# Rebuilt set-up of a fused conditional transformer block on one core

## The diff under test

The gains are loaded as one row, and PE spreads them over 128 partitions by a product with a row of ones, ahead of which stand 6 products of zeros and behind which 8; the other zero products go. SP waits for `id32`, the first part of `w_mod` and `wq_f` before it issues any other load, and the order behind the wait is new. The two `v` are cleared by POOL. DVE adds two blocks of `id32` to a small `hotc`, and one ScalarE operation makes all 40 one-hot rows from it. `id16` and the scaled gains are made after the bias rows. The groups of statistics are batch 0, 1 to 3, and 4 to 7; the last is made in iteration 0 and finished in iteration 1. The MLP's bias product moves to iteration 6, with ACT and DVE splitting its rows in place. `roots(0)` moves ahead of the copies of k and q in iteration 6, `transpose_z2(0)` behind `values(7, 1)`, and `exponentials(0, 1)` ahead of `roots(1)`. `parts_of` only changes the tiles of a branch that is taken where the gains are large.

```diff
-            sp.dma_start(gqk[:, 0, :], g_q.rearrange("(o c) -> o c", o=1).broadcast_to([P, HD])).then_inc(ld_g, 16)
-            sp.dma_start(gqk[:, 1, :], g_k.rearrange("(o c) -> o c", o=1).broadcast_to([P, HD])).then_inc(ld_g, 16)
+            sp.dma_start(gqk[:, 0, :], g_q.rearrange("(o c) -> o c", o=1)).then_inc(ld_g, 16)
+            sp.dma_start(gqk[:, 1, :], g_k.rearrange("(o c) -> o c", o=1)).then_inc(ld_g, 16)
...
-            sp.dma_start(xall[:, 1:3, :], x[1:3].rearrange("b (p i) c -> p b (i c)", i=I)).then_inc(ld_x1, 16)
+            sp.wait_ge(ld_id, 16)
+            sp.wait_ge(ld_wa, 32)
+            sp.wait_ge(ld_wq, 16 * 4)
             sp.dma_start(wm[0:HT, :, 2 * H:], w_mod[:, :, 2 * H:]).then_inc(ld_wb, 16)
+            sp.dma_start(xall[:, 1:4, :], x[1:4].rearrange("b (p i) c -> p b (i c)", i=I)).then_inc(ld_x1, 16)
+            sp.dma_start(xall[:, 4:, :], x[4:].rearrange("b (p i) c -> p b (i c)", i=I)).then_inc(ld_x2, 16)
+            sp.dma_start(b2_sb[:], b2.rearrange("(o c) -> o c", o=1).broadcast_to([B, H])).then_inc(ld_b2, 16)
             load_rows(sp, w1_f, w1, ld_w1)
-            sp.dma_start(xall[:, 3:, :], x[3:].rearrange("b (p i) c -> p b (i c)", i=I)).then_inc(ld_x2, 16)
-            sp.dma_start(b2_sb[:], b2.rearrange("(o c) -> o c", o=1).broadcast_to([B, H])).then_inc(ld_b2, 16)
...
-            pool.wait_ge(ld_id, 16)
-            nc.gpsimd.tensor_scalar(z3[BLOW:KQ, :, :], id32[BLOW:KQ, BLOW:KQ].unsqueeze(2).broadcast_to([B, B, N]), ONE, None,
-                                    ALU.mult).then_inc(pool_set.sem, 1)
-            pool.wait_ge(pool_set.sem, pool_set.after(0, "hot"))
+            for i in range(2):
+                if i == 0:
+                    pool.wait_ge(wm3_made, 2)
+                nc.gpsimd.memset(v[i][:], 0.0).then_inc(pool_set.sem, 1)
...
-                pool.wait_ge(bm_out, 2)
                 pool.wait_ge(w1_t_made, 1)
-                nc.gpsimd.tensor_copy(w1_3[BROW:KQ, :], bm_f[BROW:KQ, :]).then_inc(bm_parts.sem, 1)
-                pool.wait_ge(bm_parts.sem, bm_parts.after(0, "hi"))
-                nc.gpsimd.tensor_tensor(w1_3[BLOW:KQ, :], bm_f[BLOW:KQ, :], w1_3[BLOW:KQ, :], ALU.subtract).then_inc(bm_parts.sem, 1)
-                pool.wait_ge(bm_parts.sem, bm_parts.after(0, "lo"))
...
-                    if n == 0:
+                    if n == 1:
...
-            act.wait_ge(ld_id, 16)
-            nc.scalar.activation(z3[BROW:BLOW, :, :], id32[BROW:BLOW, BROW:BROW + B].unsqueeze(2).broadcast_to([BLOW - BROW, B, N]),
-                                 ACT.Copy, scale=ONE).then_inc(hot_high, 1)
+            act.wait_ge(set_dve.sem, set_dve.after(0, "hotc"))
+            nc.scalar.activation(z3[BROW:KQ, :, :], hotc[BROW:KQ, :].unsqueeze(2).broadcast_to([NS, B, N]), ACT.Copy, scale=ONE
+                                 ).then_inc(hot_set, 1)
...
+            act.wait_ge(set_dve.sem, set_dve.after(0, "a13"))
+            act.wait_ge(pool_set.sem, pool_set.after(0, "z3"))
+            z_high(0, prep)
...
-            act.wait_ge(pool_set.sem, pool_set.after(0, "z3"))
-            z_high(0, prep)
             squares(0, prep)
...
-                act.wait_ge(set_pe.sem, set_pe.after(0, f"bm{f}"))
-                nc.scalar.activation(bm_f[BROW:KQ, f * MLP // 2:(f + 1) * MLP // 2], ps_s[BROW:KQ, 2 + f, 0:MLP // 2],
-                                     ACT.Copy, scale=1.0 / ONE).then_inc(bm_out, 1)
             act.wait_ge(set_dve.sem, set_dve.after(0, "escale"))
...
 
                 if n:
                     exponentials(n, 0)
+                if n == 1:
+                    x_roots(rest_stats)
                 if n + 1 < B:
                     roots(n + 1, prep)
-                exponentials(n, 1)
+                if n:
+                    exponentials(n, 1)
                 if n + 1 < B:
...
-                if n == 0:
-                    x_roots(rest_stats)
...
+                elif n == B - 2:
+                    bias_high()
+
+            def bias_high():
+
+                for f in range(2):
+                    act.wait_ge(set_pe.sem, set_pe.after(0, f"bm{f}"))
+                    nc.scalar.activation(w1_3[BROW:KQ, f * MLP // 2:(f + 1) * MLP // 2], ps_x[BROW:KQ, f, 0:MLP // 2],
+                                         ACT.Copy, scale=1.0 / ONE).then_inc(bm_high, 1)
...
             exponentials(0, 0)
             squares(1, prep)
+            exponentials(0, 1)
...
+            nc.vector.memset(one_row[:], 1.0).then_inc(cleared.sem, 1)
...
-            for i in range(2):
-                nc.vector.memset(v[i][:], 0.0).then_inc(cleared.sem, 1)
-            dve.wait_ge(ld_g, 32)
...
+            dve.wait_ge(set_pe.sem, set_pe.after(0, "g"))
+            gains_in = ps_x[:, 0, 0:2 * HD]
+            nc.vector.tensor_copy(gall[:], gains_in).then_inc(D.sem, 1)
+            done("gall")
+            nc.vector.tensor_tensor(gp[:], gall[:, 0:HD], gall[:, HD:], ALU.mult).then_inc(D.sem, 1)
...
+            nc.vector.tensor_tensor(hotc[BROW:KQ, :], id32[BROW:KQ, BROW:BROW + B], id32[BROW:KQ, BLOW:BLOW + B], ALU.add
+                                    ).then_inc(D.sem, 1)
...
-            nc.vector.tensor_copy(id16[:], id32[:]).then_inc(D.sem, 1)
-            nc.vector.tensor_scalar(gsafe[:], gmax[:], 1e-30, None, ALU.max).then_inc(D.sem, 1)
...
-            nc.vector.tensor_scalar(escale[:], gsafe[:], 1.0 / (3.0 * QS * QS), None, ALU.mult).then_inc(D.sem, 1)
...
+            z_low(0, prep)
...
+            nc.vector.tensor_copy(id16[:], id32[:]).then_inc(D.sem, 1)
+            nc.vector.tensor_scalar(gsafe[:], gmax[:], 1e-30, None, ALU.max).then_inc(D.sem, 1)
...
+            nc.vector.tensor_scalar(escale[:], gsafe[:], 1.0 / (3.0 * QS * QS), None, ALU.mult).then_inc(D.sem, 1)
...
-            z_low(0, prep)
-            bias_rows(D.sem, D.after(0, "bqh"))
             dve.wait_ge(ld_x1, 16)
             x_stats(next_stats)
...
-            dve.wait_ge(ld_x2, 16)
-            x_stats(rest_stats)
-            x_aggregate(rest_stats)
...
-                    if n == 0:
+                    if n == 1:
                         x_newton(rest_stats)
...
+                    if n == B - 2:
+                        roots(0)
...
+                if n == 0:
+                    dve.wait_ge(ld_x2, 16)
+                    x_stats(rest_stats)
+                    x_aggregate(rest_stats)
...
+                elif n == B - 2:
+                    bias_low()
+
+            def bias_low():
+
+                for f in range(2):
+                    cols = slice(f * MLP // 2, (f + 1) * MLP // 2)
+                    dve.wait_ge(bm_high, f + 1)
+                    nc.vector.scalar_tensor_tensor(w1_3[BLOW:KQ, cols], ps_x[BLOW:KQ, f, 0:MLP // 2], 1.0 / ONE, w1_3[BLOW:KQ, cols],
+                                                   ALU.mult, ALU.subtract).then_inc(bm_low, 1)
...
-                if n == B - 2:
-                    roots(0)
...
-            warm(ps_x[:, 1, :], 20)
+            warm(ps_x[:, 1, :], 6)
+            pe.wait_ge(ld_g, 32)
+            pe.wait_ge(cleared.sem, cleared.after(0, "ones"))
+            mm = nc.tensor.matmul(ps_x[:, 0, 0:2 * HD], one_row[:], gqk[:].rearrange("p t d -> p (t d)"), start=True, stop=True)
+            mm.then_inc(set_pe.sem, 1)
+            warm(ps_x[:, 1, :], 8)
...
-            pe.wait_ge(pool_set.sem, pool_set.after(0, "hot"))
-            pe.wait_ge(hot_high, 1)
+            pe.wait_ge(hot_set, 1)
...
             pe.wait_ge(set_dve.sem, set_dve.after(0, "id16"))
-            warm(ps_o[:, 1, :], 8)
             transpose_k(0, prep)
-            pe.wait_ge(ld_w1, 16 * 4)
-            pe.wait_ge(late_dve.sem, late_dve.after(0, "sh23"))
-            for f in range(2):
-                shifted(ps_s[BROW:KQ, 2 + f, 0:MLP // 2], sh2, sh23, w1_f, slice(f * MLP // 2, (f + 1) * MLP // 2))
             transpose_q(0, prep)
-            warm(ps_o[:, 1, :], 4)
...
+                if k == 0:
+                    pe.wait_ge(bm_low, 2)
...
-                elif n == B - 1:
-                    transpose_z2(0)
...
+                if n == B - 1:
+                    transpose_z2(0)
...
+                elif n == B - 2:
+                    pe.wait_ge(prep.dve.sem, prep.dve.after(n + 1, "qT"))
+                    pe.wait_ge(ld_w1, 16 * 4)
+                    pe.wait_ge(late_dve.sem, late_dve.after(0, "sh23"))
+                    for f in range(2):
+                        shifted(ps_x[BROW:KQ, f, 0:MLP // 2], sh2, sh23, w1_f, slice(f * MLP // 2, (f + 1) * MLP // 2))
...
-            pe.wait_ge(bm_out, 2)
```

More of the change, by code:

```diff
@@ L118, in build @@
         sh23 = sb("sh23", [R3 + 1, 2, SLOT])
-        gqk = sb("gqk", [P, 2, HD])
+        gqk = sb("gqk", [1, 2, HD])
+        one_row = sb("one_row", [1, P])
+        hotc = sb("hotc", [KQ, B])
+        gall = sb("gall", [P, 2 * HD])
         gp = sb("gp", [P, HD])
@@ L141, in build @@
         w1_3 = sb("w1_3", [KQ, MLP], F16)
-        bm_f = sb("bm_f", [KQ, MLP])
         w2_sb = sb("w2_sb", [P, NF, H])
```

(36 more changed lines are left out.)

47 lines of the change are left out of this document (23 added, 24 removed).

## What the kernel has to compute

```python
mod = silu(c) @ w_mod + b_mod
sh_msa, sc_msa, g_msa, sh_mlp, sc_mlp, g_mlp = split(mod, 6)
xn = ln(x) * (1 + sc_msa) + sh_msa
q, k, v = heads(xn @ w_qkv + b_qkv)
q, k = ln(q) * g_q, ln(k) * g_k          # over the 9 numbers of a head
o = softmax(q @ k.T / 3) @ v
x = x + g_msa * (o @ w_proj + b_proj)
xn2 = ln(x) * (1 + sc_mlp) + sh_mlp
out = x + g_mlp * (gelu(xn2 @ w1 + b1) @ w2 + b2)
```

## The kernel as it stood

| | |
|---|---|
| median of 3 executions (lowest to highest) | 189.44 us (188.81 to 190.48) |
| the profiled execution, and its span from first to last instruction | 188.64 us, 186.8 us |
| busy in the span: PE, ACT, DVE, POOL | 87%, 56%, 63%, 39% |
| mean granted clock of PE | 0.912 |
| `id32` (64 KB) issued at, lands after | 3.58 us, 8.70 us |
| KB of other loads: `wq_f` (four on ACT's queue), `wm` first and second, x of 1 and 2, x of the rest | 182.2 + 81.0 + 33.8 + 1.7, 162 and 324, 288, 720 |

### Profiler output for the unedited kernel

How to read it: one execution, slowest core, us unless ns; L and a number is a source line. 1 busy time by engine, 2 the same in 40 slices (tenths; PEclk the granted TensorE clock), 3 DMA queues, 4 the chain that set the end, 5 groups by cost and what they waited for, 6 DMA issues and landing times.

```text
span 186.8 us, 3791 instructions
## 1 busy us (share of the span) xinstructions
PE 163.4 (87%) x1428; PEld 86.4 (46%) x1428; DVE 118.4 (63%) x310; ACT 104.0 (56%) x161; POOL 72.3 (39%) x107
## 2 busy tenths in 40 slices
PE   7431796994899999999999999996999999999892
PEld 2131144342333435454444545443437858677482
DVE  6439868563845969889797898975642635124111
ACT  2130212237838978899888897883975053260500
POOL 3049307060494714509053132539695860000000
PEclk9965558897569999999999999999999999999997
DMA  2762000005620000000000000000000010100101
...
DMA packets 5527, 6.15 MB, mean 33 GB/s; under 512 B 936, under 2 KB 5186, under 8 KB 5508
## 3 DMA queue, kind: packets, MB, share of 16 engines
...
...
## 4 chain that ended last, share of the span: by engine, by line
PE 58%; DVE 20%; ACT 7%; DMA 5%; issue 5%; POOL 3%; SPq 1%; DVEq 0%; ACTq 0%; POOLq 0%
PE ps_o L1288 14%; PE ps_o L1234 10%; PE ps_s L1270 8%; PE ps_s L1214 5%; DMA id<-in_ident 5%; PE ps_x L1136 4%; ACT pT L613 4%; PE ps_o L1243 3%; DVE nt L1353 2%; PE ps_x L1123 2%; DVE kst L823 2%; POOL z L477 2%; PE ps_x L1129 2%; PE ps_x L1125 2%; PE ps_x L1124 2%
## 5 line engine op out<-in xcount | busy, mean ns | idle before, releaser
L613 ACT ACTIVATE pT<-ps_s 128x1024 f32<-128x1024 f32 x64 | 63.3, 1020 | 13.8 <-PE ps_s L1214 8.3
L1234 PE MATMUL ps_o<-pT,v 128*32 128x256 f32 x512 | 39.9, 407 | 0.5 <-ACT pT L613 0.3
L1214 PE MATMUL ps_s<-qT,kT 32*128 32x256 f16 x256 | 25.3, 281 | 2.9 <-ACT pT L613 2.6
L1288 PE MATMUL ps_o<-w_sb,hT 128*128 128x144 f32 (+1 forms) x160 | 25.8, 304 | 0.5 <-ACT hT L663 0.5
L1288 PEld LDWEIGHTS ps_o<-w_sb,hT 128*128 128x128 f32 (+1 forms) x160 | 21.2, 188 | 4.8 <-ACT hT L663 0.7
L663 ACT ACTIVATE hT<-ps_s 128x512 f32<-128x512 f32 (+1 forms) x20 | 11.0, 555 | 20.7 <-PE ps_s L1270 20.7
L400 POOL TENSOR_TENSOR qg<-qn,gbc 128x288 f32<-128x288 f32 x8 | 7.5, 934 | 38.4 <-DVE qn L808 27.9
L1234 PEld LDWEIGHTS ps_o<-pT,v 128*32 128x32 f32 x512 | 12.0, 111 | 15.0 <-issue 8.3
L1214 PEld LDWEIGHTS ps_s<-qT,kT 32*128 32x128 f16 x256 | 7.4, 93 | 24.2 <-issue 12.7
L368 POOL TENSOR_SCALAR z<-xall,mv,rstd 128x144 f32<-128x144 f32 x14 | 14.4, 1035 | 6.5 <-DVE rstd L1357 6.5
L477 POOL TENSOR_SCALAR z<-xall,mv,rstd 128x144 f32<-128x144 f32 x16 | 13.4, 853 | 6.6 <-DVE rstd L1357 6.6
...
## 6 DMA issues: line engine op xcount, KB each, us to landing
...
wq_f<-in_w_qkv ACTq DMA_DIRECT2D x1, 182.2 KB
```

The lines of the kernel that those rows point to most:

```text
L613: nc.scalar.activation(pT[(n * U + u) % NP][:].rearrange("p g n -> p (g n)"), ps_s[:, 2 * (u % 2):2 * (u % 2) + 2, :].rearrange("p a n -> ...
L1214: mm = nc.tensor.matmul(ps_s[:, 2 * (u % 2) + a, half * N:(half + 1) * N], kT[n % 2][rows, j, i * P:(i + 1) * P], qT[n % 2][rows, j, :], s ...
L1234: mm = nc.tensor.matmul(ps_o[SLOT * g:SLOT * (g + 1), n % 2, jj * N:(jj + 1) * N], v[n % 2][:, at:at + SLOT], pT[(n * U + u) % NP][:, g, : ...
L1288: mm = nc.tensor.matmul(ps_o[:, n, i * H:(i + 1) * H], hT[k % 2][own, f, at:at + P], w2_sb[own, f, :], start=(f == 0), stop=(f == NF - 1))
```

## On the chip

Run time went down by 6.7%.

The changed kernel takes 176.37 us (median of ten executions, 176.00 to 177.59), the kernel before 189.34 (ten, 188.11 to 193.19). The ratio is 0.9335, with a 95% interval of 0.9303 to 0.9366. The forecast was 177.5 with a range of 173.0 to 182.5. Three of the ten before, 191.87 to 193.19, are over 1.5% above the fastest of them; such executions stand in the medians here, but in none of the ratios. The profiled execution of after has a span of 174.7 us against 186.8, so 12.1 us are to be explained.

The account below looks back on a forecast made before the run. Some 40 us of set-up, with its chain of waits, and one slow iteration were taken as open to the change. The terms sum to -11.95: profiled 188.64 us becomes 176.7, median 189.44 becomes 177.5, range 173 to 182.5.

Parts of the forecast that it names:

- (a): Set-up loads: the identity lands as late as before because its engines work off `wq_f` first; 180.3 us, chance 0.24.
- (c): Iterations 0 and 1: PE stays at 1.2 GHz because 18 zero products are gone; slower, 192.1 us, chance 0.03.
- the faster case: Set-up and iteration 0: identity at 8.1 us and iteration 0 at 2.4 GHz; 172.4 us, chance 0.07.
- DVE's chain: Set-up, identity's landing to PE's bias product: without POOL's one-hot operation DVE's small steps shorten; net gain 4.5 us (3.9 to 5.0).
- the back of the set-up: Ahead of `ssum`: `id16`, the gains and two more tiles of statistics now stand there; cost 0.65 us (0 to 0.8).
- Loads: Start of set-up: with other loads held back the identity lands at 9.5 us; gain 2.8 us (0 to 4.2).
- rival (b)'s second form: DVE's chain in set-up: the clears of `v` take POOL's place in full; 182 us, chance 0.09 for (b) whole.
- `ssum` to q's copy: Late set-up: zero products and the MLP's bias product leave, so q's copy ends at 35.9 instead of 39.52; gain 3.6 us.
- Iteration 0: First attention iteration: the exponential no longer waits behind `roots(1)` and ten tiles of statistics; 2.6 us off 17.9.
- Iteration 1: Second attention iteration: it gets the last group's roots, small steps on DVE and ACT; cost 0.7 us (0 to 1).
- Tail: End of attention: moved bias product costs 2.4 us, reordered `roots(0)` and `transpose_z2(0)` offset it; +0.2 (-1.0 to +1.5).
- "sure" gain from the zeros: Set-up chain on PE: zero products cost 2.73 us, called sure, against a clock loss that hangs on the gaps left.

## Afterwards

### Why the prediction was right, and where it was not

The total was right: the span fell by 12.1 us where the sum has 11.95, and rivals (a) and (c) fell. But the sum is closer than its terms, and that is luck: the landing came 1.4 us better than forecast, at the 8.0 of the faster case, and DVE's chain and the back of the set-up 0.7 and 0.8 worse.

*Loads, -2.8 (bound -4.2).* Measured -4.24, of which 0.33 by the earlier issue: the term was too small, and its reason was wrong. The forecast put the loss on the loads that are now held back and kept the broadcast reads for the far end of the range. The runs show the reverse: from issue to landing the hold is worth 0.8 us with single rows and 1.8 with broadcasts, the single rows 3.1 without the hold and 2.1 with it. That `wq_f` goes over about three engines fits: from 5 to 8 us after keeps 0.21 of 16 engines busy at 75 GB/s. The Trainium skill says that the count of engines follows from the access pattern's slowest dimension that isn't 1 ("DMA: Bandwidth & Descriptors", section "Rules for kernel authors"); the largest load of `wq_f` has three chunks outermost, and the row agrees. That the identity's last parts wait on those three engines was argued and not tried.

*DVE's chain, -4.5 (-3.9 to -5.0).* Measured -3.77, just outside. POOL's one-hot operation cost what was said: its removal alone shortens this stretch by 4.28 us, and the time by 2.1% (ratio 0.9788). The term that was mis-sized is the clears of `v`, 0.5 taken and 1.3 measured, above its bound of 1.1; rival (b)'s second form is true by that much. The two steps' own time was taken 0.2 too short (0.4 for 0.62), and what leaves between them and the head means 0.4 too small (0.63 for 1.03, as the copy of `z` is short again). The rule of the Trainium skill ("SBUF — State Buffer", section "Who interferes with whom"), that a step with two SBUF inputs runs free beside an operation that only writes and a step in a two-port mode waits, fits both here: beside the clears newton takes 0.16, standardising 1.92 instead of 0.62.

*Back of the set-up, +0.65 (0 to 0.8).* Measured +1.46. The count of the moved instructions was near (1.65 for 1.35), but the test of the flag was not counted at all: 1.14 us in which the engine shows nothing. Before, the same test left DVE idle for 0.58 us ahead of `z_low(0)`, and behind that DVE waited another 0.38 for PE's bias product anyway (its timeline at 22.90 and 24.27). Now the test stands behind the bias rows, with no wait left to hide in; why it is longer there is open.

*`ssum` to q's copy, -3.6.* Measured -3.52. *Iteration 0, -2.6.* Measured -2.66, and the cause named, the exponential behind the roots, takes it all back when it is undone alone. The waits gave a little more, 2.92; the products take 0.26 longer. The forecast had 7.4 us left at 1.2 GHz, and it is 9.54, at another place: before, iteration 0 began at 1.00 and the clock fell at 44.9 us, in the wait for the exponential; after, it has stood at 0.50 since 22.4 us, in the wait ahead of the z transposes. The bound at 2.4 GHz throughout was 11.6 and is 12.95: PE is then busy for 11.19 and waits 1.76 for ScalarE and VectorE, which halving the slow time left out. *Iteration 1, +0.7.* Measured +0.43, not taken apart.

*Tail, +0.2.* Measured +0.20, the sum of +3.45 and -3.26 where the forecast had 2.4 and 2.2: two errors that cancel. Where the last us of the moved product goes is not settled.

*Rival (c) and the zeros.* The clock did not stay low into iteration 1. The forecast's "sure" gain from the zeros was not sure, though: put back, they cost 1.39 us and return 2.31, and the time stays where it was.
